# A perceiver layer with a top-2 mixture of experts: where the router's work for the 512 tokens is placed

**Profiler page.** The page is one execution under the profiler, slowest core; times in us unless marked ns, Lnnn a source line. Parts: engine busy times, 40 slices in busy tenths (PEclk is TensorE's granted clock), DMA queues, the critical chain, the costliest instruction groups (busy, mean ns, idle before and its releaser), DMA issues.

```text
span 308.1 us, 6793 instructions
## 1 busy us (share of the span) xinstructions
PE 260.5 (85%) x2633; PEld 209.8 (68%) x2633; DVE 184.2 (60%) x451; ACT 149.5 (49%) x330; POOL 44.1 (14%) x71
## 2 busy tenths in 40 slices
PE   2699999787798878867685995999999999998970
PEld 2556766455676656656374794989999998887850
DVE  3899976898879799897644307543555633220011
ACT  1328988945545545553357433454664432443210
POOL 3897400000301220130230000000000000000000
PEclk9799999889969979995699565799999999999996
DMA  7759008344000000000000392069400000000002
GB/s 233 145 181 365 2 7 269 118 157 138 1 2 2 1 2 3 0 2 0 0 2 2 116 338 94 2 228 318 138 2 2 2 3 0 2 3 2 2 5 72
DMA packets 18070, 22.82 MB, mean 74 GB/s; under 512 B 3353, under 2 KB 15729, under 8 KB 18033
## 3 DMA queue, kind: packets, MB, share of 16 engines
q1 hardware_dynamic: 18034, 22.31, 22.1%
HBM read 21.79 MB, written 0.52 MB: 72 GB/s over the span
## 4 chain that ended last, share of the span: by engine, by line
PE 64%; DVE 19%; issue 5%; ACT 4%; POOL 4%; DMA 1%; PEldq 1%; PEld 0%; DVEq 0%; ACTq 0%; POOLq 0%
PE ps L924 14%; PE ps L909 11%; PE ps L781 5%; PE ps L875 4%; PE ps L606 3%; PE ps L617 3%; DVE qbd_lo L1312 3%; PE ps L957 3%; PE ps L662 3%; DVE nmax L1269 3%; PE ps L640 2%; PE ps L649 2%; DVE pT_lo L1274 2%; PE ps L805 2%; DVE wp L1248 1%
## 5 line engine op out<-in xcount | busy, mean ns | idle before, releaser
L924 PE MATMUL ps<-wp,hidden 128*128 128x256 f32 (+1 forms) x192 | 50.4, 392 | 1.9 <-issue 1.9
L1146 ACT ACTIVATE hidden<-ps,biasT 128x128 f32<-128x128 f32 x96 | 27.5, 369 | 31.0 <-PE ps L909 31.0
L1471 DVE CAST yp<-y 128x256 f16<-128x256 f32 x12 | 3.5, 294 | 62.3 <-ACT y L1155 62.3
L909 PE MATMUL ps<-xg,wp 128*128 128x128 f16 x576 | 39.6, 222 | 0.0
L909 PEld LDWEIGHTS ps<-xg,wp 128*128 128x128 f16 (+1 forms) x576 | 35.9, 100 | 4.6
L924 PEld LDWEIGHTS ps<-wp,hidden 128*128 128x128 f32 x192 | 33.3, 190 | 5.4 <-issue 2.5
L1045 ACT ACTIVATE prob<-ps,nmax 128x256 f32<-128x256 f32 x64 | 27.1, 479 | 18.9 <-DVE nmax L1269 18.9
L1269 DVE TENSOR_REDUCE nmax<-ps 128x2 f32<-128x512 f32 x32 | 22.0, 687 | 9.2 <-PE ps L651 8.8
L1274 DVE TENSOR_TENSOR pT_lo<-ps,pT_hi 128x512 f16<-128x512 f32 x32 | 21.9, 683 | 2.0 <-ACT pT_hi L1053 1.8
L662 PE MATMUL ps<-ident,prob 128*128 128x128 f32 x128 | 22.8, 307 | 0.0
L1053 ACT CAST pT_hi<-ps 128x512 f16<-128x512 f32 x32 | 19.0, 595 | 4.2 <-PE ps L662 4.1
(11 more groups left out here) (207 smaller groups left out, 562.1 us busy)
## 6 DMA issues: line engine op xcount, KB each, us to landing
stage<-in_L_ffn_w_dram SPq DMA_DIRECT2D x8, 1024.0 KB, 5.5
wp<-in_L_ffn_w_dram SPq DMA_DIRECT2D x8, 1024.0 KB, 8.4
ctx_ring<-in_ctx_dram SPq DMA_DIRECT2D x4, 512.0 KB, 4.7
stage<-in_L_ffn_rw_dram SPq DMA_DIRECT2D x1, 1024.0 KB, 5.8
xs<-in_x_dram SPq DMA_DIRECT2D x1, 512.0 KB, 4.0
out_dram<-xn SPq DMA_DIRECT2D x4, 128.0 KB, 2.1
wraw<-in_L_xattn_q_w_dram SPq DMA_DIRECT2D x1, 256.0 KB, 4.3
wraw<-in_L_xattn_k_w_dram SPq DMA_DIRECT2D x1, 256.0 KB, 4.5
```

Source lines behind the costliest of these rows:

```text
L909: m = pe.matmul(ps[:, 2 + half, i * P:(i + 1) * P], weights(expert(b), wl, dc * HID + hc * P, P), xg[:, b % 2, xl, dc, :], start=(n == 0), ...
L924: m = pe.matmul(ps[:, 4, 0:D], hidden32[:, b % 2, hc, :], second_weights(expert(b), hc), start=(hc == 0), stop=(hc == HC - 1))
L1146: m = act.activation(hidden32[:, b % 2, 4 * half + i, :], ps[:, 2 + half, i * P:(i + 1) * P], ACT.Silu, bias=bias, scale=1 / WSCALE)
```

**Starting point.**

| what | us |
|---|---|
| median of three runs | 310.68 (309.69 to 311.08) |
| the profiled execution's own time | 309.8 |
| its span in the trace | 308.1 |
| TensorE (PE) busy | 260.5 (85%) |
| last cross-attention shift of tile 3 ends on PE | 151.09 |
| VectorE has tile 3's first normalised stream (L1193, starts at 153.17, takes 0.41) | 153.58 |
| VectorE ends self_normalise of tile 3 (L1344, starts at 168.76, takes 1.20) | 169.96 |
| VectorE ends the low part of tile 3's router input (L1355, starts at 176.73, takes 0.42) | 177.15 |
| VectorE reads the logits | 186.05 |

**Reference program.**

```python
x = x + cross_attention(layernorm(x), ctx, mask)      # x: (8, 64, 256), 16 heads of 16, 256 keys
x = x + self_attention(layernorm(x))                  # 8 heads of 32, 64 keys, low-rank q, k, v
x = x + ffn(layernorm(x))

def ffn(x):                                           # 512 tokens, EMB 256, HID 1024, E 8, TOPK 2
    logits = silu(x @ rw1 + rb1) @ rw2 + rb2          # the router
    k_logits, k_index = top_k(logits, 2)
    k_prob = softmax(k_logits)
    out = sum over e of we[e] * (silu(x @ w1[e] + b1[e]) @ w2[e] + b2[e])
```

**Change tried.** All router chunks are taken after the eighth step of tile 3's self attention, each with 512 columns, and the logits of a chunk are four matmuls. The last pass is gone, with its SiLUs of 128 columns. The buffer of SiLU results (r32) grows from 384 to 512 columns.

```diff
-            for h, hcs in last_tile_steps(0)[0]:
+            for h in range(NH + 1, NH + 9):
                 self_step(first_stages, h)
                 self_step(last_stages, h)
-                for hc in hcs:
-                    if hc == 0:
-                        wait_low_part(pe, 0)
-                        pe.wait_ge(x3t_lo_out, TAIL)
-                    if hc >= 3:
-                        pe.wait_ge(r1_act, hc - 2)
-                    router_products(ps[:, hc % 3, early], hc, early).then_inc(r1_done, 1)
-                    if hc:
-                        router_logits(hc - 1)
+            wait_low_part(pe, 0)
             pe.wait_ge(x3t_lo_out, NT)
-            for half in range(2):
-                for i in range(4):
-                    m = router_products(ps[:, (3, 7)[half], i * P:(i + 1) * P], 4 * half + i, slice(TAIL * P, NTOK))
-                m.then_inc(r1_done, 1)
+            for hc in range(HC):
+                if hc >= 3:
+                    pe.wait_ge(r1_act, hc - 2)
+                router_products(ps[:, hc % 3, :], hc, slice(0, NTOK)).then_inc(r1_done, 1)
+                if hc:
+                    router_logits(hc - 1)
             router_logits(HC - 1)
-            for half in range(2):
-                pe.wait_ge(r1_act, HC + half + 1)
-                for i in range(4):
-                    hc = 4 * half + i
-                    m = pe.matmul(ps[:, 4, TAIL * E:NT * E], h32[:, half, i * P:(i + 1) * P], rw2_sb[:, hc, :],
-                                  start=False, stop=(hc == HC - 1), skip_group_check=True)
-            m.then_inc(lg_done, 1)
```

On ScalarE:

```diff
-            for h, hcs in steps:
-                for hc in hcs:
-                    router_silu(hc)
+            for h in range(NH + 1, NH + 9):
                 self_step(first_stages, h)
                 self_step(last_stages, h)
...
-            for hc in rest:
+            for hc in range(HC):
                 router_silu(hc)
-            for half in range(2):
-                act.wait_ge(r1_done, HC + half + 1)
-                for i in range(4):
-                    hc = 4 * half + i
-                    m = act.activation(h32[:, half, i * P:(i + 1) * P], ps[:, (3, 7)[half], i * P:(i + 1) * P],
-                                       ACT.Silu, bias=biasT[:, RB + hc:RB + hc + 1], scale=1 / WSCALE)
-                m.then_inc(r1_act, 1)
```

More of the change, by code:

```diff
@@ L55, in perceiver_layer @@
     SPLIT_AT = (1, 3, 5)
-    ROUTER_AT = (1, 1, 1, 1, 1, 1, 1, 1)
-    TAIL = NT - 1
     EXTRA = 2 * NTOK // P - 1
@@ L202, in perceiver_layer @@
         s_on = on.rearrange("p b o d -> p (b o d)").rearrange("p (t k d) -> p t k d", t=NT, d=DH)
-        r32 = qbd_lo[:, 1, 0:TAIL].rearrange("p b h q -> p (b h q)").bitcast(F32).rearrange("p (a n) -> p a n", a=2)
+        r32 = qbd_lo[:, 1, 0:NT].rearrange("p b h q -> p (b h q)").bitcast(F32).rearrange("p (a n) -> p a n", a=2)
         attn.close()
@@ L340, in xn_count @@
             return t + 1 if n == 0 else NT + 2 * t + n
-        def last_tile_steps(late):
-            hcs = [range(sum(ROUTER_AT[:k]), sum(ROUTER_AT[:k + 1])) for k in range(8)]
-            return [(NH + 1 + k, hcs[k - late] if k >= late else ()) for k in range(8)], hcs[7] if late else ()
         def self_step(stages, h):
@@ L803, in router_logits @@
                     pe.wait_ge(in_rw2, 16)
-                for t in range(TAIL):
+                for t in range(NT):
                     m = pe.matmul(ps[:, 4, t * E:(t + 1) * E], r32[:, hc % 2, t * P:(t + 1) * P], rw2_sb[:, hc, :],
                                   start=(hc == t == 0), stop=(hc == HC - 1), skip_group_check=True)
-                m.then_inc(lg_chunk, 1)
-            early = slice(0, TAIL * P)
-            for h, hcs in last_tile_steps(0)[0]:
+                m.then_inc(lg_done if hc == HC - 1 else lg_chunk, 1)
+            for h in range(NH + 1, NH + 9):
                 self_step(first_stages, h)
                 self_step(last_stages, h)
-                for hc in hcs:
-                    if hc == 0:
-                        wait_low_part(pe, 0)
-                        pe.wait_ge(x3t_lo_out, TAIL)
-                    if hc >= 3:
-                        pe.wait_ge(r1_act, hc - 2)
-                    router_products(ps[:, hc % 3, early], hc, early).then_inc(r1_done, 1)
-                    if hc:
-                        router_logits(hc - 1)
-            pe.wait_ge(x3t_lo_out, NT)
-            for half in range(2):
-                for i in range(4):
-                    m = router_products(ps[:, (3, 7)[half], i * P:(i + 1) * P], 4 * half + i, slice(TAIL * P, NTOK))
-                m.then_inc(r1_done, 1)
-            router_logits(HC - 1)
-            for half in range(2):
-                pe.wait_ge(r1_act, HC + half + 1)
-                for i in range(4):
-                    hc = 4 * half + i
-                    m = pe.matmul(ps[:, 4, TAIL * E:NT * E], h32[:, half, i * P:(i + 1) * P], rw2_sb[:, hc, :],
-                                  start=False, stop=(hc == HC - 1), skip_group_check=True)
-            m.then_inc(lg_done, 1)
+            wait_low_part(pe, 0)
+            pe.wait_ge(x3t_lo_out, NT)
+            for hc in range(HC):
[4 more added lines that the diff above has]
+                    router_logits(hc - 1)
+            router_logits(HC - 1)
             pe.wait_ge(picked_ready, 1)
@@ L1104, in router_silu @@
                     act.wait_ge(lg_chunk, hc - 1)
-                act.activation(r32[:, hc % 2, :], ps[:, hc % 3, 0:TAIL * P], ACT.Silu,
+                act.activation(r32[:, hc % 2, :], ps[:, hc % 3, :], ACT.Silu,
                                bias=biasT[:, RB + hc:RB + hc + 1], scale=1 / WSCALE).then_inc(r1_act, 1)
-            steps, rest = last_tile_steps(1)
-            for h, hcs in steps:
-                for hc in hcs:
-                    router_silu(hc)
+            for h in range(NH + 1, NH + 9):
                 self_step(first_stages, h)
```

**Forecast.** The attention chain, then the logits, gate everything up to the experts, which TensorE bounds to the end. Input at 173.8 plus 18.7 puts logits 6.5 us late; less 0.5 for the gather, 310.7 + 6 = 316.7 us, range 313.3 to 320.5.

**Effect.** Slower: a run takes 2.0% more time than it did.

| what | before | after |
|---|---|---|
| median, us | 310.88 (309.69 to 311.81) | 316.93 (316.31 to 317.28) |
| span of the profiled execution | 308.1 | 314.6 |
| TensorE busy | 260.5 (85%) | 257.7 (82%) |
| VectorE's add after tile 3's last cross-attention shift starts | 151.21 | 152.87 |
| low part of tile 3's router input is written | 177.15 | 176.01 |

The ratio is 1.0195 (95% interval 1.0155 to 1.0234): 1.95% slower. The two kernels have the same code up to the first stamp of the table (VectorE's add), and yet that stamp moved by 1.66 us; in the eight traces of this study it lies between 151.21 and 155.13.

What follows compares the result with a forecast made beforehand.

Steps and rivals of the forecast that it cites:

- 5.4 us of delays: Tile 3's self-attention chain: 2.2 us before x1's turn, 1.1 before the probabilities' copy, 1.6 before the shift, 0.5 before x2's turn.
- 2 us for matmuls at half clock: Tile 3's sparse attention steps: without the early chunks the clock stays at 0.50 and their matmuls take about 2 us longer.
- The router's block of eight chunks: Between tile 3's complete router input, about 173.8, and the logits, 192.5: eight chunks take 16.6 us plus 2, 18.7 us.
- The twelve cold matmuls: Router's first two chunks, back to back: the clock rises near their end; four microseconds at half speed add 2 us.
- The size of a chunk at full clock: Router's block: six products of 512 columns take 1.29 us and the logits of four tiles 0.79 us.
- The clock: Tile 3's attention and the router: 0.50 through the sparse steps, rising near the end of the first two chunks.
- the logits 6.5 us later: End of the router's block: the logits come at about 192.5 instead of 186.05 us, 6.5 us late.
- a gather at a better clock: The gather: it may run partly at full clock, so 0.5 us was taken off the loss.
- A clock that stays up through attention, router and gather: Rival, no loss: input at 171.7, logits at 188.4, gather and first expert matmuls save 2.8, 310.3 us; no separate chance given.
- A clock at half speed through the whole pass: Rival, the opposite danger: the clock stays at 0.50 through the router's pass, doubling it, towards 330 us; no separate chance given.

**Why the prediction was right.**

It put the time at 316.7 us, 313.3 to 320.5, almost surely slower. Measured were 316.93 against 310.88 us, ratio 1.0195 (1.0155 to 1.0234). The direction and its mechanism are shown; the closeness of the number is luck in part. Two errors cancel, and the changed kernel taken once more came 4.4 us above the kernel before (316.14 against 311.73) and not 6.

**Main cause: the router's TensorE work left the gaps of tile 3's attention and stands in line between that attention and the experts.** From the add that follows the last cross-attention shift to the reading of the logits the kernel took 34.84 us, and 42.83 with the change. With only the moving done, the chunks of tiles 0 to 2 behind the attention and the small last pass kept, it took 40.45 us; with four of those eight chunks put back into the gaps, 33.34 us. Four chunks in or out of the gaps are thus 7.11 us, more than the 6.2 us that four chunks take at full clock (0.97 + 0.59 each): with four in the gaps the granted clock was at 1.00 soon after the attention, with none it was 0.50 when the chunks began. Each of these stretches is from one trace; that of the change, 42.83 us, came out at 42.82 once more, and at 42.78 with 58 tiny matmuls added.

**What the attention got back.** The prediction said the chain would lose 5.4 us of delays (two chunks before the turn, or transpose, of x1, the stream that enters the attention; a SiLU with its table load before ScalarE's copy of the probabilities; chunks before the matmuls that shift the attention's result back and before the turn of x2, the stream that leaves it), less 2 us for matmuls at half clock: 3.35 us. It was 2.80 (25.94 to 23.14 us). The delays did go, 5.3 us by the pieces of the two chains of waits: the turn of x1 starts 2.42 us after the add instead of 4.6. The half clock costs nearer 2.5 us by the same pieces: the projections of queries take 1.24 instead of 0.73 us, the turn of the probabilities 1.13 instead of 0.66, the scores 1.45 instead of 0.88.

**The pass.** The router's block of eight chunks was to take 18.7 us from its input to the logits and took 19.69. The twelve cold matmuls were 5.05 us against 4.6 forecast, and the wait for the input, the end of the last logits and slightly longer chunks made the rest. The size of a chunk at full clock, 1.29 + 0.79, was right (1.31 + 0.79). The Trainium skill, "TensorE: Matmul & The Clock Gate", section "Wait — 56ns, not 53.3ns?", gives 215.7 ns from start to start of matmuls with 512 columns at full clock; the trace agrees nearly, 1.31 us for six, 218 ns.

**The clock.** That it would stay at half speed through the sparse attention and rise within the first two chunks was right: 0.50 until about 180.8, then 1.00. With 58 matmuls that nobody reads in the gaps the stretch fell from 42.83 to 38.42 us, so 4.4 us of the 8.0 came back with the clock; 3.6 remained, about 2.7 if the clock had been up from the first step (an estimate from the pieces that still ran at 0.50). The two causes are not apart in origin: the attention of the change was bare because the chunks had been moved out of it. The Trainium skill, "TensorE: Matmul & The Clock Gate", section "What's actually happening", says that "the default state is throttled, and activity releases the throttle"; the traces agree in the attention, 0.50 with TensorE busy 0.69 of 3.00 us, and 1.00 in the same attention after the gaps were filled. They do not agree everywhere: in the kernel before TensorE was busy without a break from 169.5 us and stood at 0.50 until after 181.5, and why is open.

**The fused pass is not the better form here.** It took 42.83 us where the separate passes took 40.45. It cannot begin before tile 3's input is complete, while the chunks of tiles 0 to 2 began 1.1 us before that, and its first two chunks have 512 instead of 384 columns, mostly at half clock (4.89 against 3.19 us from their start to the first logits, where full clock would make them 2.6 and 1.9: 1.0 us more). The prediction did not look at this, and its sum did not need it.

**The step that failed.** The prediction had the logits 6.5 us later and took 0.5 off for a gather at a better clock. The logits came 8.0 us later, counted from the add, and the gather did not gain (its first half took 1.88 us in both, and the clock was back at 0.50 there); what came back was 2.1 us where the prediction had nothing, in the skip over the unused extra blocks after the last expert matmul (3.52 to 1.45 us), and 0.8 us in the final adds and the store. The skip goes with the program: 1.45 and 1.71 us in two traces of the change, and 3.72 us in the same kernel with 58 tiny matmuls more, whose stretch up to the logits stayed at 42.78 us. (Its time rose by 4.3 us, from 316.14 to 320.40; the long step of 2.69 us is only part of that.) That this is a fetch of instructions is inferred and not shown: in all eight traces one packet of 16 KB moves on an instruction queue in that stretch, at 300.7 us in the kernel before, just ahead of the long step, and at 309.8 in the changed kernel, where no step is long; whose instructions it carries the traces do not say. The Trainium skill, "Runtime: NRT & Kernel Launch", section "Instruction fetch mechanics", says that instructions come in blocks in sequence and that a taken branch whose target is outside the pages at hand stalls for a fetch; that the long step comes and goes with the program's length and moves to another branch agrees with it.

The outcome in the profiled executions is therefore +8.0 us where the change acts, -0.3 in the experts, -2.9 at the end and +1.7 ahead of the changed code: +6.5 between the spans, beside +6.05 between the medians. The +1.7 lies within the scatter of that part (151.21 to 155.13 us in eight traces) and is not a cost that the runs tie to the change.

**The rivals.** A clock that stays up through attention, router and gather, giving 310.3 us, did not happen, and with the clock brought up by the filled gaps 3.6 us of loss were still there. A clock at half speed through the whole pass did not happen either.

**What to carry to other kernels.**

Work laid into the gaps of a latency-bound chain costs little as long as each piece is shorter than its gap, on every engine that it touches; before gathering such pieces into one block, read which of them really delay the chain. Here eight slices delayed it by 5.3 us, four by about 1.2, and moving all of them behind it made the stretch 5.6 to 8.0 us longer than with eight. With four it was 1.5 us shorter than with eight, in one trace of each, which whole launches did not resolve; whether four is the best number is not shown. When a change alters the number of instructions of an engine that branches, compare the stretch of the change and the skipped branches each by themselves.

**What the runs showed of the hardware.**

- The bare attention of tile 3 can run at either clock. The granted clock was 0.50 throughout in four traces: two of the change, one with 58 tiny matmuls added, one with the chunks moved and the small last pass kept. It was 1.00 from about 161 to 165 in a fifth that had the same TensorE work up to there. 58 matmuls of 8 columns in the gaps did not raise the clock; 58 of 384 columns did, at about 162.
- TensorE can be busy without a break and stay at half clock: 0.50 from 169.5 to 181.5 us in the kernel before, through three of the router's chunks (six float16 products of 384 columns and six small float32 matmuls each), two transposes between them and the start of the last pass.
- One skipped conditional block on TensorE's sequencer takes 0.21 us. In the five traces of programs with 2633 or 2643 matmuls one of them took 1.91 to 2.69 us, in the three of 2585 or 2597 none did.
- The part of the kernel ahead of the change, with the same instructions, ended anywhere from 151.21 to 155.13 us in eight traces, a scatter of more than half of the effect that was measured. Its cause is open; the granted clock from 56 to 80 us differed too, 0.93 in the kernel before and 0.72 in a trace that ended this part at 154.87.
